# A token/attention/mixture-of-experts tower: filler matmuls between the keys' spreading, one spread moved ahead of the small factors' products, and the second tile's queries ahead of the first tile's keys

## What was changed

`spin(n, bank, left, right)` issues n matmuls of 128x128 by 128x512 in bf16 whose results nobody reads. The change

- puts three of them into bank 2 ahead of the spreading of key 3 (behind a wait for the fourth squaring, which has read that bank), three ahead of key 4 and one behind it, and one into bank 3 behind key 5;
- spreads key 7 directly behind key 6, ahead of the four id products, so that each later spread between the frame products is one key further on;
- issues the second tile's queries ahead of the first tile's keys, and moves the router's small product from in front of the tile loop to behind the second tile's values.

```diff
             spread_key(2)
+            pe.wait_ge(squares_ready, 4)
+            spin(3, 2, zeros[:, 0:P], zeros[:, 0:512])
             spread_key(3)
+            spin(3, 2, zeros[:, 0:P], zeros[:, 0:512])
             spread_key(4)
+            spin(1, 2, zeros[:, 0:P], zeros[:, 0:512])
...
             last.then_inc(w_vo_ready, 1)
             spread_key(5)
+            spin(1, 3, zeros[:, 0:P], zeros[:, 0:512])
...
             spread_key(6)
+            spread_key(7)
             for c in range(4):
...
             for c in range(1, 4):
                 mm(ps[:, c, :], ft[:, 0:P], wall[:, c * HD:(c + 1) * HD], start=True, stop=True)\
                     .then_inc(factor_products, 1)
-                spread_key(c + 6)
-            for b in range(10, B):
+                spread_key(c + 7)
+            for b in range(11, B):
                 spread_key(b)
...
             last.then_inc(shift_turned, 1)
+            expand_q(1)
...
             expand_k(0)
-            pe.wait_ge(kt_used, NB)
-            pe.wait_ge(loaded_router, 6 * 16)
-            mm(ps[:, 7, 0:E], cfv("centre"), wrt[:, 0:E], start=True, stop=True).then_inc(router_centred, 1)
             for n in range(NB + 2):
                 if 1 <= n < NB:
-                    expand_q(n)
+                    if n >= 2:
+                        expand_q(n)
                     expand_k(n)
                     expand_u(n)
+                if n == 1:
+                    pe.wait_ge(kt_used, NB)
+                    pe.wait_ge(loaded_router, 6 * 16)
+                    mm(ps[:, 7, 0:E], cfv("centre"), wrt[:, 0:E], start=True, stop=True).then_inc(router_centred, 1)
```

## The program it belongs to

```python
# x: (16, 512) int32 token ids in 0..15
h = tok(x)                                   # embedding (89 columns) beside an STFT magnitude projection (39 columns)
h = h + attn(layernorm(h))                   # linear attention, 8 heads of 64
h = h + ffn(layernorm(h))                    # 32 experts, each takes its top 256 of the 8192 tokens

# tok
onehot = one_hot(ids, 16); spec = abs(rfft(frames(onehot, 64) * window))      # 9 frames of 64 for a row of 512
stft_enc = einsum('bli,io->blo', upsampled(spec), proj_w) + proj_b
h = concatenate([emb_table[ids], stft_enc], -1)

# attn
q, k, v = split(layer_norm(x) @ w_qkv.T)
q = softmax(q, axis=-1) * 64 ** -0.5         # over the 64 columns of a head
k = softmax(k, axis=-2)                      # over the tokens of a row
context = einsum('bhnd,bhne->bhde', k, v)
out = layer_norm(einsum('bhde,bhnd->bhne', context, q) @ w_out.T)
```

## The kernel as it stood

| what | value |
|---|---|
| time, median of 3 | 444.49 us (442.57 to 447.78) |
| the profiled execution: its own time | 447.79 us |
| its span | 446.0 us |
| TensorE / VectorE / ScalarE / GpSimd busy | 76% / 61% / 36% / 53% |
| chain of waits, by engine | TensorE 36%, VectorE 20%, GpSimd 20%, issue 13% |

### Profiler output for the unedited kernel

The page is one execution under the profiler, slowest core; times in us unless marked ns, Lnnn a source line. Parts: engine busy times, 40 slices in busy tenths (PEclk is TensorE's granted clock), DMA queues, the critical chain, the costliest instruction groups (busy, mean ns, idle before and its releaser), DMA issues.

```text
span 446.0 us, 7402 instructions
## 1 busy us (share of the span) xinstructions
PE 337.8 (76%) x2635; PEld 244.8 (55%) x2648; DVE 270.4 (61%) x944; ACT 162.4 (36%) x317; POOL 234.5 (53%) x217
## 2 busy tenths in 40 slices
PE   6977779999998877697977786877676488665710
PEld 2614527778777634465456674656565366454610
DVE  6588978978884889757759779866332211221010
ACT  4241167655553585122324222333232123222300
POOL 4043037646542400000077877788888788887752
PEclk9588669999999969979888879999888976889675
DMA  6428973000000403542112332333333233333321
GB/s 165 120 78 253 290 262 92 3 2 1 1 2 1 127 1 106 140 135 87 49 51 40 49 46 42 47 40 48 49 46 43 46 47 46 47 47 47 46 18 17
DMA packets 39475, 30.96 MB, mean 69 GB/s; under 512 B 7810, under 2 KB 34728, under 8 KB 39440
## 3 DMA queue, kind: packets, MB, share of 16 engines
q1 hardware_dynamic: 27055, 20.82, 15.9%
q0 software_dynamic: 12384, 9.68, 15.3%
HBM read 18.53 MB, written 11.95 MB: 68 GB/s over the span
## 4 chain that ended last, share of the span: by engine, by line
PE 36%; DVE 20%; POOL 20%; issue 13%; DMA 5%; SPq 3%; ACT 3%; POOLq 0%; DVEq 0%; ACTq 0%
POOL out_dram L652 14%; POOL arC L638 6%; DVE arB L1543 5%; PE ps L823 4%; PE ps L834 4%; PE ps L738 4%; PE ps L824 3%; DMA arC<-rows,rowi 3%; PE ps L668 3%; PE ps L1045 3%; PE ps L1055 3%; SPq L535 2%; PE ps L862 2%; DMA out_dram<-arC,toki 1%; DVE oh L1294 1%
## 5 line engine op out<-in xcount | busy, mean ns | idle before, releaser
L652 POOL DMA_INDIRECT out_dram<-arC,toki x64 | 104.5, 1632 | 29.1 <-issue 16.7
L1658 DVE TENSOR_SCALAR arC<-ps,arC 128x128 f32<-128x128 f32 x64 | 19.5, 346 | 96.8 <-PE ps L1055 96.8
L1045 PE MATMUL ps<-arC,arA 128*128 128x256 f32 (+1 forms) x192 | 66.3, 486 | 15.5 <-ACT arC L1253 15.5
L638 POOL DMA_INDIRECT arC<-rows,rowi x64 | 64.2, 1003 | 23.6 <-issue 18.9
L1055 PEld LDWEIGHTS ps<-arA,arC 128*128 128x128 f32 (+1 forms) x384 | 60.9, 236 | 5.7 <-issue 3.0
L1261 ACT ACTIVATE arC<-ps,bup 128x256 f32<-128x256 f32 (+1 forms) x96 | 43.2, 472 | 49.0 <-PE ps L1045 48.7
L1055 PE MATMUL ps<-arA,arC 128*128 128x128 f32 (+1 forms) x384 | 59.6, 316 | 0.8 <-DVE arC L1658 0.8
L1045 PEld LDWEIGHTS ps<-arC,arA 128*128 128x128 f32 (+1 forms) x192 | 37.4, 213 | 30.2 <-ACT arC L1253 23.4
L1253 ACT ACTIVATE arC<-ps 128x256 f32<-128x256 f32 x32 | 12.3, 383 | 86.1 <-PE ps L1032 86.1
L1543 DVE SCALAR_TENSOR_TENSOR arB<-arB,cand 128x288 bf16<-128x288 f32 x84 | 39.2, 517 | 1.0
L1032 PE MATMUL ps<-cf,arC 128*128 128x128 f32 x64 | 14.7, 314 | 29.7 <-DMA arC<-rows,rowi 29.7
(11 more groups left out here) (261 smaller groups left out, 668.7 us busy)
## 6 DMA issues: line engine op xcount, KB each, us to landing
out_dram<-arC SPq DMA_DIRECT2D x16, 256.0 KB, 2.2
arA<-in_w_up SPq DMA_DIRECT2D x1, 1364.0 KB
arA<-in_w_down SPq DMA_DIRECT2D x1, 1360.0 KB
arA<-factors SPq DMA_DIRECT2D x6, 216.0 KB
rows<-arB SPq DMA_DIRECT2D x1, 1024.0 KB
arC<-rows,rowi POOLq DMA_INDIRECT x64, 2.6
out_dram<-arC,toki POOLq DMA_INDIRECT x64
arA<-factors SPq DMA_DIRECT2D x6, 144.0 KB
```

Of the source, the lines that this page charges most:

```text
L638: pool.indirect_dma_start(xg[:, e % 4, h, :], None, table, bass.IndirectOffsetOnAxis(ap=rowi[:, 2 * e + h:2 * e + h + 1], axis=0))\
L652: pool.indirect_dma_start(out, bass.IndirectOffsetOnAxis(ap=toki[:, 2 * n + h:2 * n + h + 1], axis=0), eo[:, n % 4, h, :], None, compute_o ...
L1045: mm(ps[0:n, 1 + k, 0:CAP], wup[:, e // GS, k * P:k * P + n], xgT[:, e % 2, :], start=True, stop=True).then_inc(up_ready, 1)
```

## Measured

Run time went down by 0.66%.

The changed kernel takes 443.47 us (median of 22 runs, 438.44 to 449.55), the kernel before 445.51 us (22 runs, 442.24 to 448.89). The ratio is 0.9934, with a 95% interval of 0.9906 to 0.9962: about 2.9 us, with 1.7 to 4.2 us inside the interval. The medians of all runs lie 2.0 us apart; the ratio compares only executions in the faster of two states in which both kernels run. The profiled execution of the changed kernel took 443.12 us, its span is 441.3 us.

A forecast was written before the change was run, and what follows sets the result against it. It took TensorE at half speed to bound the kernel where the change acts first. 4.0 - 0.3 - 0.3 gives 3.4 us with the clock held, about 2 us with half; likeliest 441.3 us, range 437.5 to 445.0.

The forecast's parts named there:

- The doubt whether the clock holds: In the projection, whose matmuls are small: if TensorE's clock falls halfway, about 2.5 us of the gain stay.
- The lead of 4.0 us: Ahead of the tile loop: TensorE's time saved in projection, first frame product, id products and transposes, about 4 us.
- the value product: Behind the projection on TensorE: runs beside VectorE's centring, so little of its gain counts; no size given.
- 2.4 us for the projection: The projection's 32 matmuls, 4.72 us of the chain, take about half if the fillers hold the clock.
- 0.65 for the first frame product: The first frame product takes 1.71 us, later ones 1.06 us at full clock: 0.65 us saved.
- about 1 for the id products and the transposes: TensorE's id products and transposes between projection and later frame products: about 1 us saved.
- VectorE handed this lead on: VectorE, saturated from about 26 to 40 us, began late only from waiting for products and spreads, so passes the lead on.
- key 7's earlier spread: Spreading key 7 earlier fills one of VectorE's idle stretches; no size given.
- The 0.3 us that the fillers were to overrun their holes: Fillers between the spreads ahead of the projection run longer than TensorE's holes: about 0.3 us lost.
- The loop's order: Tile loop's start: keys and ScalarE some 0.7 us later, VectorE's second queries about 1 us sooner; 0.3 us lost.

## Looking back

### Why the prediction was right in its cause, and where its terms missed

The forecast was 441.3 us (437.5 to 445.0), from 444.49 us: 3.2 us faster, through filler matmuls that hold TensorE's clock. Measured were 443.47 us and a ratio of 0.9934 (0.9906 to 0.9962), which is 2.9 us. Beside it the kernel before took 445.51 us, 1.0 us more than the forecast started from.

**The main cause: the clock.** In the kernel before, the granted clock was 0.57 from 10 to 14 us and 0.50 (1.2 GHz) from 14 to 24 us, after TensorE had been busy for only 1.24 of the 2.00 us from 8 to 10. With the fillers it is busy for 2.00 of these 2.00 us, and the clock stays at 1.00 (2.4 GHz) until about 25 us. The projection's 32 matmuls took 2.40 us instead of 4.72. With the fillers as the only change the kernel took 443.14 us (ratio 0.9929, 0.9897 to 0.9962), as much as the whole change brings; with the moves of the spreads and of the tile loop alone it took 444.90 us (ratio 0.998, 0.995 to 1.001). The Trainium skill, "TensorE: Matmul & The Clock Gate", section "What's actually happening", says that the throttled clock is the default and that activity releases it, with the two levels 1.2 and 2.4 GHz. The trace agrees on the levels, 0.50 and 1.00 in these rows. Activity that does no useful work kept the upper one here; but TensorE was busy for 9.67 of the 10.00 us from 14 to 24 us in the kernel before, and the clock stayed at 0.50.

**The doubt whether the clock holds.** The prediction allowed for a fall halfway through the projection, because its matmuls are small (39 columns), and kept 2.5 us of the lead for that case. It didn't happen: the clock was 1.00 from 8 to 24 us in the changed kernel, with the fillers alone, and with only the six fillers ahead of keys 3 and 4.

**The lead of 4.0 us was too small a term, above all by the value product.** The prediction added 2.4 us for the projection, 0.65 for the first frame product and about 1 for the id products and the transposes. Of the value product, the 16 matmuls directly behind the projection, it said that little of the gain counts, because VectorE centres the factors beside it. The chain of waits of the kernel before, then of the changed one:

```profile
16.06 2.01 PE ps L711 x16
18.07 0.54 PE ps L676
18.61 0.41 PE ps L718
...
22.46 1.85 PE ps L726 x8
```

```profile
14.30 1.09 PE ps L715 x16
...
16.06 0.33 PE ps L723
...
18.71 0.99 PE ps L732 x8
```

Before, the centring was done at about 17.8 us, but the transposes stood behind the value product and key 5's spread on TensorE, both at half clock, and began at 18.61. From the projection's end to the transposes it took 2.55 us before and 1.76 us now, which is about what the centring itself takes: 0.8 us gained. From the transposes to the first frame product it is 0.6 us (1.61, 1.04), and the id products give 0.9 us (1.85, 0.99): together 1.4 us, where about 1 was predicted. From the projection's start to the second frame product TensorE went from 12.97 to 7.80 us, 5.2 us instead of 4.0.

VectorE handed this lead on, as predicted. Its layer-norm statistics, the first work behind the spreads, began at 30.6 us instead of 35.9: 5.3 us. In the traced execution of the changed kernel, however, all work ran 0.5 us late before any edit acts (key 2's spread at 9.05 us, before at 8.55), so the change is worth 5.8 us up to there, and the fillers alone 5.3 us by the same count. The 0.5 us between them is key 7's earlier spread. It was predicted to fill an idle stretch of VectorE, without a size. VectorE's longest wait for a spread from 8 to 34 us had been the one for key 7, behind the id products and a frame product (waited for: us in total, times, longest):

```profile
DVE oh L1294 <- PE ps L676: 4.2, 3, 1.9
```

With the fillers alone the longest is 1.0 us, in the changed kernel 0.61 us. These are differences of single traces. The 0.3 us that the fillers were to overrun their holes did not show: from key 2's spread to the projection it took 2.72 us before and 2.68 us in the changed kernel.

**Part of the lead was given back in the stage of the keys' maxima, which the prediction did not look at.** From the statistics to the maxima's negation the kernel before took 21.3 us; with the fillers, in four different kernels, 22.1 us each time. VectorE's reduction there waits for TensorE where it did not before (group from 40 to 58 us: busy us, mean ns, then idle before it and its releaser; first the kernel before, then the changed one):

```profile
L1391 DVE TENSOR_REDUCE mx<-ps 128x4 f32<-128x512 f32 x16 | 9.8, 684 | 0.0
L764 PE MATMUL ps<-arC,arA 121*128 121x128 bf16 x72 | 7.9, 254 | 2.9 <-DVE mx L1391 2.5
```

```profile
L1400 DVE TENSOR_REDUCE mx<-ps 128x4 f32<-128x512 f32 x16 | 9.9, 685 | 0.8 <-PE ps L770 0.8
```

The chain shows where. In both kernels 28 of the keys' matmuls in a row take 4.20 us at half clock (from 46.48 and from 41.20 us). Behind them two groups of eight small matmuls (L772, now L778) alternate with the keys' own. Before, the chain leaves TensorE after the first of these groups:

```profile
50.68 0.85 PE ps L772 x8
51.53 0.28 PE ps L764 x4
...
51.83 3.76 DVE mx L1391 x6
```

In the changed kernel both groups and the keys behind them are on it, at half clock:

```profile
45.39 0.85 PE ps L778 x8
46.25 0.43 PE ps L770 x4
46.67 0.85 PE ps L778 x8
47.53 0.44 PE ps L770 x4
...
47.99 3.13 DVE mx L1400 x5
```

The clock came back at about 51.5 us before, in the midst of this part, and at about 49.2 us in the changed kernel, behind it. The reduction waits 0.19 and 0.59 us there, which is the 0.8 us. Why the clock comes back later within this stage now was not tried.

**The loop's order costs more than 0.3 us at the start of the tile loop.** The changed kernel issues the second tile's queries ahead of the first tile's keys. The mechanism was predicted: the second queries need VectorE's shift of the first ones, so the keys behind them come late. ScalarE's first keys came 0.5 us later than in the old order (0.7 was predicted), VectorE's second queries 0.5 us sooner (1 us was predicted). But the first context (VectorE's first use of a context product) came 12.6 us after the maxima's negation, against 11.6 us with only the loop's order put back, 11.7 us with the fillers alone and 11.9 us with six of them: 0.7 to 1.0 us. TensorE waits 1.00 us for that shift and 0.78 us for ScalarE's keys, where in the old order, with the fillers alone, it waited 0.68 and 0.22 us. The 0.88 us more lie just ahead of a stretch in which it has no idle time to make them up:

```profile
57.00:63.00 6.00, 6.00 (x19) 2.96 (x18) 4.08 (x8) 5.99 (x11) 4.15 (x6) 0.52 0.38 99
```

That is the changed kernel: TensorE busy 6.00 of 6.00 us at a clock of 0.52, ScalarE 5.99, VectorE 4.08. The prediction had ScalarE as the full engine and put the router's small product, moved by the same edit, at nothing. In the old order that product ran in one of TensorE's waits; now it takes 0.27 us of the chain in this full stretch. How the rest divides was not tried.

Of this loss, 0.5 to 0.9 us is left at the last context, 81.9 us behind the maxima's negation, against 81.4 us in the kernel before and 81.0 to 81.2 in the kernels with the old order and fillers. With the loop's order put back alone the kernel took 442.79 us, ratio 0.9916 (0.9883 to 0.9949) against 0.9934; these intervals overlap, so in the whole time the loss is not shown.

**Sum.** Terms that were too small and terms that were too large or missing nearly cancelled, and that the gain came out near the forecast is in this part luck. The lead was 5.3 us at the statistics, 4.5 at the maxima, 4.0 at the last context and 4.0 at the first count of the routing's search (169.8 - 165.8); counted from key 2's spread each is 0.5 us more. Behind that point the kernels do the same work: it took 276.2 us before, 275.5 in the changed kernel, 278.5 with the fillers alone, 276.9 with six and 275.4 with the order put back. That scatter of 3 us in single executions is as large as the effect, and it is why single spans (441.3 against 446.0 us) must not be read as the gain. A lead of 4.0 us would be a ratio of 0.991, which lies inside the interval of 0.9906 to 0.9962, one of 4.5 us would be 0.990, just below it; whether part of it is lost in the routing and the experts stays open.

### What to carry to other kernels

Where TensorE works in short bursts behind another engine's results, look at the granted clock of what comes right after: holes of 0.76 and 0.66 us between spreads here stood ahead of 13 us of work at half speed, and a handful of dead matmuls that fill them, and no more, kept it at full speed at no cost that shows. Put them in the holes that stand ahead of the fall; more of them behind it showed no gain here. Work that runs beside another engine's can still be on the path, when what comes behind it on its own in-order engine is awaited: check which of the two ends last. Don't move an instruction ahead of another on an in-order engine when its own operand comes later than the other's, and don't move a small one out of a hole: the engine idles or works for it, and that counts wherever it is full soon afterwards.

### What the runs showed of the hardware

TensorE's clock fell without any long idle time: in the kernel before, TensorE was busy for 1.24 of the 2.00 us from 8 to 10, its longest wait was 0.76 us, and the clock went to half at about 10.5 us, within a second wait of 0.66 us. It then stayed at 0.50 although TensorE was busy for 9.67 of the 10.00 us from 14 to 24 us (small fp32 matmuls and their weight loads), while the same matmuls, begun at full clock, kept it at 1.00 in the kernel with only the six fillers, which adds nothing among them. Busy time as the profile counts it does not tell by itself whether the clock will rise.
